# Passing x through five joints of a GNN and FFN stack in three pieces of 128, 128 and 256 columns

### Which function is being tuned?

```python
def _layernorm(x, axis=-1, eps=1e-05):
    m = jnp.mean(x, axis=axis, keepdims=True)
    v = jnp.var(x, axis=axis, keepdims=True)
    return (x - m) / jnp.sqrt(v + eps)
...
x = x + _L1_gnn_ref(_layernorm(x, axis=-1), edge_index, ...)   # (x + neighbours) @ W1.T, relu, @ W2.T, layernorm
x = x + _L1_ffn_ref(_layernorm(x, axis=-1)[None], ...)[0]      # 8 experts of 32 hidden columns, the best one
x = x + _L2_gnn_ref(_layernorm(x, axis=-1), ...)               # 4 experts of 2 layers: neighbours @ Wl + h @ Wr
x = x + _L2_ffn_ref(_layernorm(x, axis=-1)[None], ...)[0]      # 8 experts of 2048 hidden columns, tree of gates
x = x + _L3_gnn_ref(_layernorm(x, axis=-1), ...)               # attention over edges: Wq, Wk, Wv, Wo
x = x + _L3_ffn_ref(_layernorm(x, axis=-1)[None], ...)[0]      # 8 experts and a shared one, silu
```

### What does the change do?

At five of the joints (l1g, l1f, l2g, l3g, l3f) the columns of x go through normalisation, turn, rounding and low halves in three pieces, of 128, 128 and 256 columns, and each piece has a PSUM bank: `wt[1]`, `tp` and `wt[0]`. The joints l0g, l0f and l2f keep their two halves. The waits are renumbered by pieces: the first matmul of a product waits for the first piece, the second for the second, the third for the third.

```diff
+IN_THREE = ("l1g", "l1f", "l2g", "l3g", "l3f")
+def pieces(tag):
+    return ((0, 1), (1, 2), (2, KC)) if tag in IN_THREE else ((0, 2), (2, KC))
...
+        def x_turned(tag, i):
+            a, b = pieces(tag)[i]
+            return (turned if len(pieces(tag)) == 2 else [wt[1], tp, wt[0]])[i][:, 0:(b - a) * P].rearrange(
+                "p (c n) -> p c n", n=P)
...
             def round_x(tag, plain):
-                for part in range(2):
-                    act.wait_ge(sm("xt"), half_of("xt", tag, part))
-                    copy_turned(part, x_hi).then_inc(sm("xhi"), 1)
+                for i, (a, b) in enumerate(pieces(tag)):
+                    act.wait_ge(sm("xt"), piece_of("xt", tag, i))
+                    act.activation(x_hi[:, a:b], x_turned(tag, i), ACT.Copy).then_inc(sm("xhi"), 1)
...
-                    if high is not None and i in (0, KC // 2):
-                        pe.wait_ge(high[0], high[1] + i // (KC // 2))
+                    if high is not None and i in high[2]:
+                        pe.wait_ge(high[0], high[1] + high[2].index(i))
...
             def turn_x(tag):
                 keep_clock(BRIDGE[tag])
-                for part in range(2):
-                    pe.wait_ge(sm("xn"), half_of("xn", tag, part))
-                    turn_half(XN, part, sm("xt"))
+                for i, (a, b) in enumerate(pieces(tag)):
+                    pe.wait_ge(sm("xn"), piece_of("xn", tag, i))
+                    for c in range(a, b):
+                        last = pe.transpose(x_turned(tag, i)[:, c - a], XN[:, c * P:(c + 1) * P], ident[:])
+                    last.then_inc(sm("xt"), 1)
...
             def normalise_x(tag):
                 dve.wait_ge(sm("rstd"), nth("rstd", tag))
-                for cols in COL_HALVES:
+                for a, b in pieces(tag):
+                    cols = slice(a * P, b * P)
                     dve.tensor_scalar(XN[:, cols], X[:, cols], mv[:, 0:1], rstd[:, 1:2], ALU.subtract,
                                       ALU.mult).then_inc(sm("xn"), 1)
...
             def low_x(tag):
-                for part in range(2):
-                    dve.wait_ge(sm("xhi"), half_of("xhi", tag, part))
-                    low_half(part, x_hi, x_lo).then_inc(sm("xlo"), 1)
+                for i, (a, b) in enumerate(pieces(tag)):
+                    dve.wait_ge(sm("xhi"), piece_of("xhi", tag, i))
+                    dve.tensor_tensor(x_lo[:, a:b], x_turned(tag, i), x_hi[:, a:b].bitcast(F32), ALU.subtract).then_inc(
+                        sm("xlo"), 1)
```

More of the change, by code:

```diff
@@ L119, in nth, with piece_of, last_of @@
     return STAGES[stage].index(tag) + 1
-def half_of(stage, tag, part):
-    return 2 * (nth(stage, tag) - 1) + part + 1
+IN_THREE = ("l1g", "l1f", "l2g", "l3g", "l3f")
+def pieces(tag):
+    return ((0, 1), (1, 2), (2, KC)) if tag in IN_THREE else ((0, 2), (2, KC))
+def piece_of(stage, tag, i):
+    return sum(len(pieces(t)) for t in STAGES[stage][:nth(stage, tag) - 1]) + i + 1
+def last_of(stage, tag):
+    return piece_of(stage, tag, len(pieces(tag)) - 1)
 def agg_slot(e):
@@ L462, in plain_x @@
             def plain_x(tag, ready):
-                for part in range(2):
-                    act.wait_ge(sm(ready), half_of(ready, tag, part))
-                    copy_turned(part, XT).then_inc(sm("xt32"), 1)
+                for i, (a, b) in enumerate(pieces(tag)):
+                    act.wait_ge(sm(ready), piece_of(ready, tag, i))
+                    act.activation(XT[:, a:b], x_turned(tag, i), ACT.Copy).then_inc(sm("xt32"), 1)
             def round_x(tag, plain):
-                for part in range(2):
-                    act.wait_ge(sm("xt"), half_of("xt", tag, part))
-                    copy_turned(part, x_hi).then_inc(sm("xhi"), 1)
+                for i, (a, b) in enumerate(pieces(tag)):
+                    act.wait_ge(sm("xt"), piece_of("xt", tag, i))
+                    act.activation(x_hi[:, a:b], x_turned(tag, i), ACT.Copy).then_inc(sm("xhi"), 1)
                 if plain:
@@ L763, in product_halves @@
                     for i, (xs, ws, k) in enumerate(passes):
-                        if part == 0 and high is not None and i in (0, KC // 2):
-                            pe.wait_ge(high[0], high[1] + i // (KC // 2))
+                        if part == 0 and high is not None and i in high[2]:
+                            pe.wait_ge(high[0], high[1] + high[2].index(i))
                         if part == 0 and i == KC:
@@ L797, in turn_x, with rounded_x @@
                 keep_clock(BRIDGE[tag])
-                for part in range(2):
-                    pe.wait_ge(sm("xn"), half_of("xn", tag, part))
-                    turn_half(XN, part, sm("xt"))
+                for i, (a, b) in enumerate(pieces(tag)):
[3 more added lines that the diff above has]
+                    last.then_inc(sm("xt"), 1)
+            def rounded_x(tag):
+                return sm("xhi"), piece_of("xhi", tag, 0), [a for a, _ in pieces(tag)]
             def logits(tag, w, E):
                 for c in range(KC):
-                    if c % 2 == 0:
-                        pe.wait_ge(sm("xt32"), half_of("xt32", tag, c // 2))
+                    starts = [a for a, _ in pieces(tag)]
+                    if c in starts:
+                        pe.wait_ge(sm("xt32"), piece_of("xt32", tag, starts.index(c)))
                     last = pe.matmul(ms[:, 0:E], XT[:, c], w[:, c, 0:E], start=c == 0, stop=c == KC - 1)
@@ L826, in step @@
                     if s == 0:
-                        high = (sm("xhi"), half_of("xhi", pipe.tag, 0))
-                        low = (sm("xlo"), half_of("xlo", pipe.tag, 1))
+                        high = rounded_x(pipe.tag)
+                        low = (sm("xlo"), last_of("xlo", pipe.tag))
                     if s < pipe.lead:
@@ L897, in _ @@
             weighted_edges(range(3))
-            pe.wait_ge(sm("xt32"), half_of("xt32", "l0g", 1))
+            pe.wait_ge(sm("xt32"), last_of("xt32", "l0g"))
             pe.wait_ge(sm("emb_in"), 16)
@@ L956, in _ @@
             keep_clock(BRIDGE["l1g"])
[L957 to L961, removed]
+            for i, (a, b) in enumerate(pieces("l1g")):
+                pe.wait_ge(sm("xn"), piece_of("xn", "l1g", i))
+                for c in range(a, b):
+                    last = pe.matmul(x_turned("l1g", i)[:, c - a], XN[:, c * P:(c + 1) * P], agg1[:], start=True,
                                      stop=True)
@@ L966, in turn_l1g @@
                 turn_half(h[:, 0], part, sm("l1g_hT"))
-            product_halves(G_L1G, (y[1], pre[0]), x_hi, x_lo, False, True, (sm("xlo"), half_of("xlo", "l1g", 1)),
-                           sm("l1g_up_left"), (sm("xhi"), half_of("xhi", "l1g", 0)), lambda: turn_l1g(0))
+            product_halves(G_L1G, (y[1], pre[0]), x_hi, x_lo, False, True, (sm("xlo"), last_of("xlo", "l1g")),
+                           sm("l1g_up_left"), rounded_x("l1g"), lambda: turn_l1g(0))
             def down(part, rows):
@@ L1036, in _ @@
                         pe.matmul(pre[s % 2][:], sel_all[:, 2 * s], bias_hl[:], start=True, stop=False)
-                    product(g, pre[s % 2][:], x_hi, x_lo, False, False, low=(sm("xlo"), half_of("xlo", "l2g", 1)),
-                            high=(sm("xhi"), half_of("xhi", "l2g", 0)))
+                    product(g, pre[s % 2][:], x_hi, x_lo, False, False, low=(sm("xlo"), last_of("xlo", "l2g")),
+                            high=rounded_x("l2g"))
                     if s == 0:
@@ L1083, in _ @@
             turn_x("l3g")
-            product(G_L3G, pre[0][:], x_hi, x_lo, True, True, low=(sm("xlo"), half_of("xlo", "l3g", 1)),
-                    high=(sm("xhi"), half_of("xhi", "l3g", 0)))
+            product(G_L3G, pre[0][:], x_hi, x_lo, True, True, low=(sm("xlo"), last_of("xlo", "l3g")),
+                    high=rounded_x("l3g"))
             product(G_L3G + 1, pre[1][:], x_hi, x_lo, True, True)
@@ L1146, in _ @@
             product_halves(G_L3G + 3, (pre[1], y[1]), hT_hi[:, 0], hT_lo[:, 0], True, True, (sm("l3g_aTlo"), 2),
-                           sm("l3g_left"), (sm("l3g_aThi"), 1))
+                           sm("l3g_left"), (sm("l3g_aThi"), 1, [0, 2]))
             keep_clock(22)
```

### What did one profiled run look like?

The page is one execution under the profiler, slowest core; times in us unless marked ns, Lnnn a source line. Parts: engine busy times, 40 slices in busy tenths (PEclk is TensorE's granted clock), DMA queues, the critical chain, the costliest instruction groups (busy, mean ns, idle before and its releaser), DMA issues.

```text
span 548.7 us, 8426 instructions
## 1 busy us (share of the span) xinstructions
PE 536.8 (98%) x2822; PEld 448.0 (82%) x2822; DVE 503.0 (92%) x496; ACT 427.9 (78%) x447; POOL 101.3 (18%) x72
## 2 busy tenths in 40 slices
PE   8899999999999999999999999999998999999998
PEld 7778888888788887888888888888967878888887
DVE  7899999988898988999999999999898989989996
ACT  6778888874487879888888888888855297887883
POOL 2053340000000003443443443410000000000000
PEclk9999999999999999999999999999999999999999
DMA  7989999995189876999999999999962579999910
GB/s 274 398 300 424 421 420 407 370 340 219 30 325 358 312 282 238 345 346 349 362 363 346 355 360 338 360 366 348 422 237 76 184 269 382 348 369 361 334 50 20
DMA packets 27629, 170.19 MB, mean 310 GB/s; under 512 B 4818, under 2 KB 5203, under 8 KB 7628
## 3 DMA queue, kind: packets, MB, share of 16 engines
q1 hardware_dynamic: 26868, 168.48, 80.9%
q10 hardware_dynamic: 734, 1.37, 0.9%
HBM read 169.57 MB, written 0.26 MB: 310 GB/s over the span
## 4 chain that ended last, share of the span: by engine, by line
PE 87%; DVE 5%; ACT 2%; issue 1%; POOL 0%; DVEq 0%; ACTq 0%; POOLq 0%
PE pre L752 36%; PE y L752 34%; PE tp L780 6%; PE y L772 3%; PE pre L772 2%; DVE w_lo L1246 1%; PE wt L794 1%; ACT w_hi L446 1%; PE wt L1054 1%; PE ms L807 1%; PE ms L772 1%; PE tp L787 1%; DVE st_halves L1191 0%; POOL rstd L384 0%; DVE XN L1212 0%
## 5 line engine op out<-in xcount | busy, mean ns | idle before, releaser
L1246 DVE TENSOR_TENSOR w_lo<-raw,w_hi 128x2048 fp32r<-128x2048 f32 x144 | 337.3, 2367 | 21.4 <-ACT w_hi L446 20.2
L446 ACT ACTIVATE w_hi<-raw 128x2048 fp32r<-128x2048 f32 x151 | 286.1, 1917 | 0.0
L519 ACT ACTIVATE hT_hi<-tp 128x512 fp32r<-128x512 f32 x66 | 39.5, 599 | 52.2 <-PE tp L780 52.1
L752 PE MATMUL pre<-w_hi,x_hi 128*128 128x512 f32 x288 | 78.1, 393 | 1.1 <-ACT x_hi L459 1.1
L752 PE MATMUL pre<-w_lo,x_hi 128*128 128x512 f32 x288 | 77.6, 391 | 0.2 <-DVE w_lo L1246 0.2
L752 PE MATMUL pre<-w_hi,x_lo 128*128 128x512 f32 x288 | 77.3, 390 | 0.0
L752 PE MATMUL y<-w_hi,hT_hi 128*128 128x512 f32 x252 | 73.9, 415 | 0.0
L752 PE MATMUL y<-w_lo,hT_hi 128*128 128x512 f32 x252 | 68.1, 392 | 0.0
L752 PE MATMUL y<-w_hi,hT_lo 128*128 128x512 f32 x252 | 67.7, 390 | 0.0
L752 PEld LDWEIGHTS pre<-w_lo,x_hi 128*128 128x128 f32 x288 | 53.7, 188 | 12.6 <-DVE w_lo L1246 1.3
L752 PEld LDWEIGHTS pre<-w_hi,x_hi 128*128 128x128 f32 x288 | 53.4, 188 | 12.8 <-issue 1.9
(11 more groups left out here) (386 smaller groups left out, 529.9 us busy)
## 6 DMA issues: line engine op xcount, KB each, us to landing
raw<-in_chunks SPq DMA_DIRECT2D x156, 1024.0 KB, 5.3
bias_wide<-in_L_ffn_b SPq DMA_DIRECT2D x4, 256.0 KB, 10.8
bias_wide<-in_L_ffn_b ACTq DMA_DIRECT2D x4, 256.0 KB, 6.3
side<-in_L_gnn_emb SPq DMA_DIRECT2D x1, 512.0 KB, 3.9
affine<-in_L_ffn_W SPq DMA_DIRECT2D x1, 512.0 KB, 6.3
side<-in_L_ffn_W SPq DMA_DIRECT2D x1, 512.0 KB, 11.0
affine<-in_L_gnn_ln_g SPq DMA_DIRECT2D x2, 256.0 KB, 5.8
affine<-in_L_gnn_ln_b SPq DMA_DIRECT2D x2, 256.0 KB, 6.7
```

The costliest lines, as they stand in the source:

```text
L446: act.activation(w_hi[:, g % SPLIT_SLOTS], raw[:, g % RAW_SLOTS], ACT.Copy).then_inc(w_hi_ready, 4)
L519: act.activation(hT_hi[:, (s - 1) % 2], tp[:].rearrange("p (c n) -> p c n", n=P), ACT.Copy).then_inc(hT_hi_ready, 1)
L752: last = pe.matmul(dst, xs[:, k], ws[:, k], start=start and i == 0, stop=stop and i == len(passes) - 1, skip_group_check=seeded)
L1246: dve.tensor_tensor(w_lo[:, i], raw[:, g % RAW_SLOTS], w_hi[:, i].bitcast(F32), ALU.subtract).then_inc(w_lo_ready, 4)
```

### How long did it take before?

| what | value |
|---|---|
| time, median of three | 550.41 us |
| profiled execution, its own time | 550.4 us |
| its span in the trace | 548.7 us |
| TensorE (PE) busy | 536.8 us, 98% |
| VectorE (DVE) busy | 503.0 us, 92% |
| ScalarE (ACT) busy | 427.9 us, 78% |
| GpSimd (POOL) busy | 101.3 us, 18% |
| mean granted TensorE clock | 1.0 |
| chain of waits: PE, DVE, ACT | 87%, 5%, 2% |

### What did the forecast say?

TensorE, 98% busy, was taken to bound the kernel, so a joint costs what TensorE waits in it. Minus 0.25 us and plus 0.25 us sum to no change: 550.4 us, range 549.7 to 551.0.

### Did it help?

New time over old: 1.0014, so close to no change.

The changed kernel takes 551.45 us (median of 20 executions, 551.26 to 551.82); 20 executions of the kernel before had a median of 550.67 us (550.32 to 551.24). The ratio is 1.0014, with a 95% interval of 1.0008 to 1.0020, so the loss lies between about 0.4 and 1.1 us, or 0.14% in the middle.

What follows compares the result with a forecast made beforehand.

Steps and rivals of the forecast that it cites:

- 0.25 us gained at the joints l1f and l3f: TensorE's wait for x shortens at two joints: 0.15 us at l3f and 0.1 us at l1f.
- 0.25 us lost at l1g, l2g and l3g: Extra instructions delay TensorE: 0.1 us each at l1g and l3g, 0.05 us at l2g.
- the price of one more instruction: At l3f, an extra instruction ahead of the last 256 columns' rounding costs VectorE about 0.05 us.
- 0.13 us off a normalising instruction: The smaller first piece shortens the normalising ahead of the first matmul by 0.13 us.
- The gain of 0.35 us for the first piece: First matmul starts some 0.35 us sooner: 0.13 us off normalising, 0.11 off turning, 0.11 off rounding.
- the 0.15 us forecast: At l3f the third matmul, at about 432.48 before, can start near 432.3; 0.15 us gained.
- 0.1 us of gain: At l1f the logits wait on XT as the matmuls at l3f wait on x: 0.1 us gained.
- The way to slower that the forecast named: Five extra VectorE instructions at l1g, l3g, l2g cost 0.28 us each: plus 1.4 us, 551.8 us; over 0.2% slower 0.05.

### Why the forecast of no change was wrong

A joint is the stretch between two layers in which VectorE normalises x, TensorE turns it, ScalarE rounds it and VectorE forms its low half; VectorE also forms `w_lo`, the low part of the weights, in the same queue. The forecast was 550.4 us, in a range of 549.7 to 551.0, as the balance of 0.25 us gained at the joints l1f and l3f and 0.25 us lost at l1g, l2g and l3g. The kernel took 551.45 us, against 550.67 before. Of the 1.05 us between forecast and measurement 0.26 are in the starting point, which the forecast took from three executions (550.41 us). The change was within 0.2%, as the forecast gave 0.87 for; that it would be nothing was wrong.

**The main cause.** At each of the five joints the change adds one normalising instruction to VectorE, and this costs VectorE's queue 0.19 us where mean and rstd are applied and 0.13 us where the mean alone is. TensorE waits at all these joints for something that comes after it: the last 256 columns, or `w_lo`. With the normalising alone split in three, and nothing started sooner, the kernel took 551.77 us against 550.61, and its trace lost 0.75 us from l1g to the end, where the changed kernel's lost 0.66. With the normalising put back to halves and all the rest of the change kept, it took 550.47 against 550.61. With the normalising alone in four and in eight instructions the traces lost 1.40 and 4.74 us.

**The step that failed: the price of one more instruction, put at 0.05 us.** The forecast gave no row for it. Its other terms lead near it: it took 0.13 us off a normalising instruction for 128 columns less, which is 0.41 us for 256 columns less 0.28 us for 128. But the 0.28 us is of another `tensor_scalar`, with one operation and one per-row scalar, and the normalising has two of each. Like with like stood in the same trace. Lines of the kernel before, from the groups of its tile XN (engine, operation and tile, then min/median/max in ns):

```profile
L1212 DVE TENSOR_SCALAR XN<-X,mv,rstd x12: 406/412/414, 5.6 to 203.7; 128x256 f32<-128x256 f32 x12
...
L1219 DVE TENSOR_SCALAR XN<-X,mv x4: 343/350/377, 398.1 to 430.8; 128x256 f32<-128x256 f32 x4
```

With one scalar 256 columns took 0.35 us and 128 took 0.28: half the columns save 0.07 us, not 0.13. Two halves held the queue for 0.65 us, from the first to the start of the work behind them, so one step was about 0.32. Without 0.13 us it would be 0.19, and two quarters in place of a half would cost 2 x 0.19 - 0.32 = 0.06 us more, about the forecast's price. Without 0.07 us it is 0.25, and they cost 2 x 0.25 - 0.32 = 0.18 us more. With two, three, four and eight instructions the queue was held for 0.65, 0.84, 1.03 and 1.79 us: 0.27 us for the 512 columns and 0.19 us for every instruction. By the Trainium skill ("VectorE: DVE Perf Modes", the section on the perf-mode tier table) a float32 `tensor_scalar` within SBUF handles two elements in a cycle. The Trainium skill gives VectorE's clock on that page as 0.96 GHz (section "Specifications"). The trace agrees: 512 columns in 0.27 us are two in each such cycle. By the Trainium skill's section on the TRN2 errata, on the same page, such operations pay a fixed cost per instruction, so that small tiles pay it each time. The trace agrees here too, with 0.13 to 0.19 us for each instruction.

**The gain of 0.35 us for the first piece** was also too high on this account: counted from the start of GpSimd's rstd instruction at l3f (430.59 us before, 431.52 in the changed kernel), the first matmul started after 1.39 us before and after 1.11 us in the changed kernel, 0.28 us sooner. As forecast the load of x for the third matmul then waits for the last 256 columns (0.30 us in the trace), and the second pass starts 0.13 us sooner, against the 0.15 us forecast.

**At l3f that gain did not reach the end.** The forecast stopped at the first product. Behind it VectorE has to form the last low halves, split weights, find the route and, once ScalarE has rounded the next weights, split again: the `w_lo` that ends this stretch starts 12.50 us after rstd where it was 12.43 us, and the product that needs it 14.85 us after rstd where it was 14.78. TensorE's 0.13 us ahead were spent in that wait, and l3f lost 0.07 us. With the normalising in halves TensorE was 0.23 us ahead at the second pass and 0.07 us at the later product: there too the chain that begins on VectorE decides.

**At l1f** 0.1 us of gain were forecast and 0.07 us lost: the first logits did start sooner (1.84 us after rstd instead of 1.97), but the loads for the third waited 0.22 us for the last 256 columns. With the normalising in halves the same three-piece turn gained 0.12 us, so the mechanism was right and the extra instruction undid it.

**At l1g, l3g and l2g** the direction was right, and the waits were the ones named (`w_lo`, the low halves, the turn of the last piece). The sizes were 0.25, 0.16 and 0.18 us instead of 0.1, 0.1 and 0.05, since each held the same mis-sized instruction. At l1g and l3g 0.06 us were still lost with the normalising in halves; at l1g that is about what the third low-half instruction adds between the starts of `w_lo` and of the matmuls on low x (2.53 us instead of 2.48).

**The way to slower that the forecast named** (each extra VectorE instruction at its whole 0.28 us, 1.4 us in all) was the right mechanism, with the price too high: 0.19 or 0.13 us, once for each of five joints and partly hidden, and 0.66 us from l1g on. Slower by over 0.2% had a chance of 0.05, and at 0.14% it did not come to that.

**What stays open.** Of the measured 0.78 us (0.4 to 1.1) the stretch from l1g to the end shows 0.66. The rest is within what single executions differ by. The stretch ahead of l1g was between 0.21 and 0.87 us later than in the kernel before's one profile, in kernels with the same code there. That profile's execution lay 0.27 us below the median of its kernel, which would account for most of the 0.34 us of the changed kernel; what moves that stretch is not known.

### To carry to other kernels

A smaller first piece starts the next engine sooner only by what its columns cost (here 0.07 us for 128 columns); the fixed part of the instruction is paid again (0.13 to 0.19 us), and it delays the last piece and everything queued behind it. Before splitting an instruction, read its price from two widths of the same form, with the same operands, and look at which event the consumer waits for last: if that is the last piece or the queue behind it, the split loses. In this kernel the split of turn, rounding and low halves, with the normalising left whole, gained 0.12 and 0.08 us in the trace at the two joints that x itself ends (l1f and l3f), nothing at l2g, and lost 0.06 us at l1g and l3g, where VectorE's queue ends the wait; the time, 550.47 us against 550.61, does not tell it from no change.

### What did the runs show of the hardware?

For `tensor_scalar` on float32 in SBUF, with one instruction directly behind the other, VectorE's queue was held 0.27 us for 512 columns plus 0.19 us for each instruction that subtracts one per-row scalar and multiplies by another, or 0.13 us for one that only subtracts, at 2, 3, 4 and 8 instructions alike. The second operation with its per-row scalar thus costs 0.06 us for an instruction, and nothing by columns; which of the two it is, the operation or its scalar, no run here separates.
